# Expert-weight splitting: casts on VectorE in steps 52 to 67, subtractions on GpSimd in every third step from 54 to 99

### What is the reference?

```python
x = x + jnp.tanh(g_xattn[0]) * _L0_xattn_ref(_layernorm(x, axis=-1), ctx_1024, ...)  # 16 heads, 256 queries, 1601 keys
x = x + jnp.tanh(g_ffn[0]) * _L0_ffn_ref(_layernorm(x, axis=-1), router_w, w1, w2)

def _L0_ffn_ref(x, router_w, w1, w2):        # E = 8 experts, D = 128, H = 512
    probs = jax.nn.softmax(xf @ router_w.T, axis=-1)
    topv, topi = jax.lax.top_k(probs, 2)
    ...
    h = jax.nn.gelu(jnp.einsum('td,edh->teh', xf, w1), approximate=False)
    y = jnp.einsum('teh,ehd->ted', h, w2)
    out = jnp.einsum('te,ted->td', cw, y)
```

### What does the change do?

The cast to FP32R stays on VectorE and moves from steps 90 to 105 to steps 52 to 67, one in each step. The subtraction moves to GpSimd, ahead of its own subtraction of the step, in steps 54, 57, ..., 99; it waits for its cast by a new semaphore. The drain between the two is gone.

```diff
-SPLIT_AT = NS - KT - 1
+ROUND_AT = 4 * KT
+SPLIT_AT = ROUND_AT + 2
+SPLIT_STEP = 3
...
+                def split_experts(part):
+                    e, layer = divmod(part, 2)
+                    raw, hi, lo = ((w1_raw, w1_hi, w1_lo), (w2_raw, w2_hi, w2_lo))[layer]
+                    pool.wait_ge(w_hi_done, part + 1)
+                    nc.gpsimd.tensor_tensor(lo[:, e, :], raw[:, e, :], hi[:, e, :], ALU.subtract).then_inc(w_split, 1)
+
                 for s in range(NS):
+                    part, off = divmod(s - SPLIT_AT, SPLIT_STEP)
+                    if off == 0 and 0 <= part < 2 * E:
+                        split_experts(part)
...
-                def split_experts(part):
+                def round_experts(part):
 
                     e, layer = divmod(part, 2)
-                    raw, hi, lo = ((w1_raw, w1_hi, w1_lo), (w2_raw, w2_hi, w2_lo))[layer]
+                    raw, hi = ((w1_raw, w1_hi), (w2_raw, w2_hi))[layer]
                     dve.wait_ge(experts_in[layer], 16)
-                    dve.tensor_copy(hi[:, e, :], raw[:, e, :])
-                    dve.drain()
-                    dve.tensor_tensor(lo[:, e, :], raw[:, e, :], hi[:, e, :], ALU.subtract).then_inc(w_split, 1)
+                    dve.tensor_copy(hi[:, e, :], raw[:, e, :]).then_inc(w_hi_done, 1)
...
-                    if SPLIT_AT <= s < SPLIT_AT + 2 * E:
-                        split_experts(s - SPLIT_AT)
+                    if ROUND_AT <= s < ROUND_AT + 2 * E:
+                        round_experts(s - ROUND_AT)
```

More of the change, by code:

```diff
@@ L281, in build @@
             sem(n) for n in ("scores_done", "exp_done", "lo_dve", "lo_pool", "pv_done", "o_evac"))
-        rw_split, order_ready, pick_made, pick_ready, w_split = (
-            sem(n) for n in ("rw_split", "order_ready", "pick_made", "pick_ready", "w_split"))
+        rw_split, order_ready, pick_made, pick_ready, w_split, w_hi_done = (
+            sem(n) for n in ("rw_split", "order_ready", "pick_made", "pick_ready", "w_split", "w_hi_done"))
         znormed, z_hi_done, exps_done, cw_ready = (
```

### What does the profiler show before the change?

The page is one execution under the profiler, slowest core; times in us unless marked ns, Lnnn a source line. Parts: engine busy times, 40 slices in busy tenths (PEclk is TensorE's granted clock), DMA queues, the critical chain, the costliest instruction groups (busy, mean ns, idle before and its releaser), DMA issues.

```text
span 424.8 us, 9648 instructions; the slowest of 8 cores (417.2 to 424.8 us)
## 1 busy us (share of the span) xinstructions
PE 354.7 (83%) x3786; PEld 279.7 (66%) x3786; DVE 337.8 (80%) x690; ACT 298.3 (70%) x574; POOL 207.0 (49%) x167
## 2 busy tenths in 40 slices
PE   0179898778999889899999899899686788979784
PEld 0146466656777567687788688688464567978783
DVE  3897879879979689986995887897978999574844
ACT  1285347667788689789987788889666757636771
POOL 3422245377678445565665556556444543323322
PEclk9998969989999899999999999999989889989998
DMA  7314029210010003000000100100000000000000
GB/s 197 85 35 132 2 31 302 67 26 2 2 26 3 2 2 65 2 4 19 9 2 2 26 3 2 27 2 3 2 2 0 2 3 2 0 2 0 2 14 12
DMA packets 6361, 11.86 MB, mean 28 GB/s; under 512 B 1322, under 2 KB 4140, under 8 KB 6316
## 3 DMA queue, kind: packets, MB, share of 16 engines
q1 hardware_dynamic: 5260, 7.06, 6.8%
q0 software_dynamic: 1056, 4.19, 3.7%
HBM read 8.00 MB, written 0.26 MB: 19 GB/s over the span
## 4 chain that ended last, share of the span: by engine, by line
PE 47%; DVE 25%; ACT 8%; issue 7%; POOL 5%; DVEq 4%; POOLq 2%; DMA 2%; ACTq 0%
PE PS L1172 8%; PE PS L1088 7%; PE PS L1173 6%; DVE cm L857 5%; DVE PL L898 4%; PE PS L1196 4%; POOL PL L637 4%; PE PS L1239 4%; PE PS L1200 3%; PE PS L1198 3%; PE PS L1222 3%; DVE w_lo L843 2%; DVEq L842 2%; DMA ctx_sb<-ctx_dram 2%; ACT P L533 1%
## 5 line engine op out<-in xcount | busy, mean ns | idle before, releaser
L637 POOL TENSOR_TENSOR PL<-P,PH 128x640 f16<-128x640 f32 (+1 forms) x104 | 152.5, 1467 | 121.0 <-ACT P L533 120.6
L857 DVE TENSOR_REDUCE cm<-PS 128x1 f32<-128x400 f32 x224 | 118.3, 565 | 17.2 <-PE PS L1088 15.9
L1196 PE MATMUL PS<-VH,PH 128*128 128x65 f16 (+1 forms) x832 | 91.1, 198 | 16.2 <-DVE PL L898 10.1
L1172 PE MATMUL PS<-QH,K 128*128 128x512 f32 (+1 forms) x208 | 98.7, 474 | 3.9 <-ACT P L533 3.9
L1196 PEld LDWEIGHTS PS<-VH,PH 128*128 128x128 f16 (+1 forms) x832 | 76.0, 99 | 39.2 <-DVE PL L898 15.3
L898 DVE TENSOR_TENSOR PL<-P,PH 128x384 f16<-128x384 f32 (+1 forms) x104 | 78.7, 756 | 19.9 <-ACT P L525 18.6
L1198 PE MATMUL PS<-VL,PH 128*128 128x64 f16 (+1 forms) x832 | 89.9, 195 | 0.0
L1200 PE MATMUL PS<-VH,PL 128*128 128x65 f16 (+1 forms) x832 | 89.6, 195 | 0.0
L1173 PE MATMUL PS<-QL,K 128*128 128x512 f32 (+1 forms) x208 | 85.0, 408 | 0.0
L529 ACT ACTIVATE PH<-PS 128x512 f16<-128x512 f32 (+1 forms) x104 | 63.0, 606 | 26.7 <-PE PS L1173 26.0
L1088 PE MATMUL PS<-K,QH 128*128 128x400 f32 x224 | 72.2, 374 | 10.0 <-DVE cm L857 7.2
(11 more groups left out here) (179 smaller groups left out, 563.7 us busy)
## 6 DMA issues: line engine op xcount, KB each, us to landing
w_raw<-w_dram POOLq DMA_DIRECT2D x2, 2048.0 KB, 16.5
QH<-QH SPq DMA_DIRECT2D x8, 256.0 KB, 3.0
ctx_sb<-ctx_dram SPq DMA_DIRECT2D x2, 768.0 KB, 6.4
K<-K SPq DMA_DIRECT2D x2, 416.0 KB, 3.9
wq_sb<-Wq_dram SPq DMA_DIRECT2D x1, 512.0 KB, 8.2
w_raw<-Wff_dram SPq DMA_DIRECT2D x1, 512.0 KB, 7.5
wo_sb<-Wo_dram SPq DMA_DIRECT2D x1, 512.0 KB, 9.4
QL<-mxT SPq DMA_DIRECT2D x32, 1.0 KB
```

Source lines behind the costliest of these rows:

```text
L637: nc.gpsimd.tensor_tensor(PL[0:kp, s % PRING, LOWD:GC], P32[0:kp, s % 2, LOWD:GC], PH[0:kp, s % PRING, LOWD:GC], ALU.subtract).then_inc(lo ...
L857: dve.tensor_reduce(cm[:, m // MC, m % MC:m % MC + 1], bank[:, 0:MCHUNKS[m % MC][1]], AX.X, ALU.max).then_inc(free, 1)
L1172: pe.matmul(bank, K1[b][:, ks], QH[:, c0:c0 + CH], start=True, stop=False)
L1196: pe.matmul(O[:, half, o0:o0 + DH + 1], hi, VH[0:kp, b, kt, :], start=(kt == 0 and k == 0), stop=False, skip_group_check=True)
```

### How fast was the old version?

| what | value |
|---|---|
| median of 3 runs | 427.93 us (427.14 to 428.5) |
| span of the profiled execution, slowest core | 424.8 us |
| TensorE, VectorE, ScalarE, GpSimd busy, whole span | 83%, 80%, 70%, 49% |
| 200 to 220 us: TensorE, VectorE, ScalarE, GpSimd busy | 19.41, 18.66, 18.09, 12.88 us |
| 220 to 240 us: the same | 19.90, 13.49, 16.62, 10.55 us |
| 240 to 260 us: the same | 18.64, 17.61, 16.15, 10.44 us |
| 330 to 345 us: the same | 12.22, 13.79, 8.90, 7.43 us, granted TensorE clock 0.80 |
| first and last low-part subtraction of GpSimd (steps 0 and 103) | 61.1 and 353.7 us |

### What was predicted before the run?

VectorE was taken to bound the last 13 attention steps, with ScalarE bounding them after the change. Net: 427.9 - 7 (gain there) + 3.5 (cost at 200 to 345 us) = 424.4 us, range 420.0 to 430.5.

### What happened to the run time?

Slower: a run takes 2.2% more time than it did.

The kernel became slower: 437.61 us (median of 4 runs, 436.48 to 438.69) against 427.98 us, a ratio of 1.022 with a 95% interval of 1.0178 to 1.0262. The profiled execution took 436.48 us, with a span of 434.7 us on its slowest core, core 4. A median here counts every run of a kernel, while a ratio compares only its runs in the faster of the chip's two states with such runs of the kernel before from the same session, where that kernel took 426.05 to 427.98 us.

What follows compares the result with a forecast made beforehand.

Steps and rivals of the forecast that it cites:

- The gain at the end, 7 us: Last 13 attention steps: splits leaving VectorE return 6.0 us of TensorE and ScalarE idling, plus about 1 us from faster matmuls.
- A piece nearly fits a gap and delays GpSimd's own subtraction little: At 200 to 345 us: a 512-column subtraction takes 1.1 us on GpSimd, against 1.15 us idle a step.
- VectorE's and GpSimd's subtractions exclude each other, so pieces hold VectorE for up to 1.1 us: At 200 to 345 us: some of the 16 new GpSimd subtractions hold VectorE, each for up to 1.1 us.
- Most of the hold and of the casts is covered by the one step of lead that the low part has over its use, so 3 to 4 us reach the path: At 200 to 345 us: low-part lead covers most of VectorE's holds and 6.7 us of casts; 3 to 4 us remain.
- The strongest way to the other side, every piece holding VectorE, 10 us on the path, 431 us: In steps without slack, 17.6 us more on VectorE puts some 10 us on the path against 7 gained; chance of slower 0.25.

### Why was the prediction wrong?

The main cause of the 9.6 us is the move of the 16 subtractions to GpSimd in steps 54 to 99. There each of them can hold VectorE, whose own low-part subtractions and, behind them, reductions of the maxima come late. TensorE waits for the reductions, 9.1 us instead of 3.7 in steps 52 to 90, and its granted clock falls with the waiting, from 0.99 to 0.96. With the casts moved out of the way, to steps 36 to 51, the 13 subtractions between the marks of steps 52 and 90 alone made that stretch 11.9 us longer, of the 14.7 us that the whole change cost there, and VectorE took 10.9 us longer for the work that it had there before. Steps 90 to 103 gave 5.6 us back.

- *The gain at the end, 7 us.* The size was a little high: 5.6 us, of which 4.3 us were idle time of TensorE (10.0 to 5.7 us) and 1.3 us shorter busy time (31.1 to 29.8). That it came from the whole split leaving VectorE was wrong. With the casts alone moved away the end won 5.1 us, so moving the subtractions to GpSimd as well added only 0.5 us: TensorE's wait for VectorE's low part fell from 6.0 to 2.6 us, but that for GpSimd's rose from 0.5 to 3.0. With the same subtractions in the same steps on VectorE the end won 8.3 us.
- *A piece nearly fits a gap and delays GpSimd's own subtraction little.* A piece took 1.28 us, not 1.1, and the gap of 1.15 us was a mean: on core 7 more than half of the gaps in steps 52 to 89 were under 0.9 us. GpSimd's subtraction started 0.58 us after its exponential instead of 0.08. That this is harmless held in steps 52 to 90: the kernel before, with GpSimd made 0.63 us late by waiting alone, took 0.9997 of its time. At the end, where VectorE had less to do, it did cost: there TensorE's wait for GpSimd's low part rose to 3.0 us.
- *VectorE's and GpSimd's subtractions exclude each other, so pieces hold VectorE for up to 1.1 us.* Right in kind, and visible line by line: a VectorE subtraction of 0.55 us took 1.75 us under GpSimd's work, a hold of 1.2 us, and 2.61 us, a hold of 2.1 us, where two GpSimd instructions followed each other.
- *Most of the hold and of the casts is covered by the one step of lead that the low part has over its use, so 3 to 4 us reach the path.* This is the step that failed. Measured were 14.7 us: 3.4 us for the casts alone, 11.9 us for the pieces alone. The low part itself was nearly covered: TensorE's wait for VectorE's low part grew only from 3.1 to 4.0 us in steps 52 to 90. But that lead doesn't cover what stands behind the low part on VectorE. The reductions of the maxima came late, and TensorE's wait for them grew by 5.4 us, the largest part of its 9.6 us of new idle time. The other 5.1 us were TensorE's own matmuls taking longer, at a granted clock of 0.96 instead of 0.99, for which the forecast had no term. Nor was there much lead to spend: in the kernel before, VectorE's subtraction ended 2.03 us after the exponential that releases it, in steps of 2.30 us in the median. After the change it ended 3.31 us late, and the stretch became longer by two thirds of the time added to VectorE (15.2 us for 23.3 us, on one core).
- *The strongest way to the other side, every piece holding VectorE, 10 us on the path, 431 us.* It named the hold that did cost the time and was too small as well: it counted 1.1 us for a piece, nothing for the casts being held, which was another 6.9 us on VectorE, and nothing for the clock. The clock's part was about 3 us where it could be read: with the casts moved to earlier steps, two cores at 0.99 took 109.0 and 109.1 us for the stretch, five at 0.95 to 0.96 took 111.8 to 112.8 us.

That VectorE is the way was shown from three sides: its busy time for the same work rises by 10.9 us under the pieces alone; the same subtractions on VectorE in the same steps, 105.7 us busy as well, made the stretch as long (113.4 against 114.7 us); and a late GpSimd alone cost 0.7 us there. So the price in these steps hardly depends on the engine that does the subtraction: on GpSimd it is paid through the hold. Not shown is what a late low-part subtraction would cost without late reductions. Two runs that delayed VectorE's subtraction by a wait moved its end by only 0.1 and 0.3 us and decided nothing, and with 17 us of VectorE's time freed, by reducing over half of the columns, the change still cost 11.8 us in the stretch.

The Trainium skill has the warning on the page "Perfetto Trace Analysis", section "Optimizing Scalar/DVE Operations": since GpSimd and VectorE share a port, moving work between those two might not help. The runs agree: the stretch took 114.7 us with the subtractions on GpSimd and 113.4 us with them on VectorE, and the whole kernel took 1.022 and 1.0076 of the time before.

### What carries over to other kernels?

Before work goes from VectorE to an idle GpSimd, list which VectorE instructions work on SBUF alone, and charge each new GpSimd instruction to VectorE with a good part of its length: here 13 pieces of 1.28 us, 16.6 us together, made VectorE's other work 10.9 us longer. Before a delay is called covered, measure the lead (end of the work minus the event that released it), and list what stands behind the delayed instruction on its engine: here its consumer waited 0.9 us more for the low part and 5.4 us more for the reductions behind it. Look which part of a change brings the gain: moving the casts alone made this kernel faster, 0.9942 (0.9912 to 0.9972), and the subtractions on GpSimd turned that into a loss.

### What did the hardware show that I had not expected?

A VectorE instruction that is held isn't always next when GpSimd's instruction ends. In the kernel with the casts earlier, a subtraction of VectorE began at 284.37 us (core 0) under a piece that ended at 285.19 us, GpSimd's own subtraction began at 285.16 us, and VectorE ended only at 286.98 us, 2.61 us for 0.55 us of work. In the kernel after (core 4), a cast that waited from 257.01 us got through at the end of the first GpSimd instruction, after 1.45 us. Small instructions pay the same price: the scaling of a 128x8 tile, 0.17 us at its shortest, took 1.37 us at 242.80 us on the same core, under a GpSimd subtraction from 242.74 to 244.15 us.
